# Reordering the instruction streams around the first layer norm and linear layer of a two-layer transformer kernel

### Which function is being tuned?

```python
x = layernorm(x + attn0(x))          # 32 heads of 16, 8 kv heads, causal softmax, out projection Wo
x = layernorm(x + x @ W.T + bias)    # W = q_scales * (q_vals - 128): the first linear layer
x = layernorm(x + attn1(x))          # 32 heads of 128, 8 kv heads, alibi with sqrt distance
x = layernorm(x + x @ w)             # w: int8 codes
```

### What was edited?

The arithmetic is unchanged; instructions move within their streams. Within VectorE's loop the low part of unit 12 moves to the head of iteration 13; the first norm's statistics move from the end of iteration 12 to behind unit 14's scaling, and its apply step from the end of iteration 13 into iteration 14, behind unit 13's low part; one low part of the linear layer's weight goes behind the apply step. On TensorE `values0(13)` goes ahead of the transposition of the normed tile. After the loop the second linear sum, its statistics and moments go ahead of the low part of the second tile's attention output (`out_lo(v, 1)`), and on GpSimd the second norm's rstd goes ahead of its piece of V0's low part (`chunk_lo("V0")`).

```diff
-        T_OUT, T_OUT_LO, T_WO, T_SUM, T_STATS, T_APPLY, T_X1 = 9, 10, 10, 12, 12, 13, 14
+        T_OUT, T_OUT_LO, T_WO, T_SUM, T_RSTD, T_X1 = 9, 10, 10, 12, 13, 14
...
             for n in range(FIRST1):
-                if n == T_APPLY:
+                if n == T_RSTD:
                     hold(pool, consts_set, 3)
                     norm_rstd(pool, LN["attn0", 0])
...
             add_bias(pool, 1, 0)
+            norm_rstd(pool, LN["ffn0", 0])
             chunk_lo("V0")
-            norm_rstd(pool, LN["ffn0", 0])
             chunk_lo("V1")
...
             for n in range(FIRST1):
+                if n == FIRST1 - 3:
+                    part_lo(v, parts_before(n) - 1)
                 if n + 2 < FIRST1:
                     unit_min(v, n + 2, 1)
                 if n + 1 < FIRST1:
                     unit_rec(v, n + 1)
-                if n == T_STATS + 1:
-                    norm_moments(v, LN["attn0", 0])
-                if n == FIRST1 - 3:
-                    part_lo(v, parts_before(n) - 1)
                 if n + 1 in NORM_DVE:
                     unit_norm_dve(v, n + 1)
-                if n == FIRST1 - 2:
-                    v.wait_ge(wf_hi, KC)
-                    nc.vector.tensor_tensor(Wl[1][:, KC - 1, :], qv[:, KC - 1, :].bitcast(F32),
-                                            Wh[1][:, KC - 1, :].bitcast(F32), ALU.subtract).then_inc(wf_lo_dve, 1)
+                if n == FIRST1 - 3:
+                    norm_stats(v, LN["attn0", 0])
+                    norm_moments(v, LN["attn0", 0])
                 if n == FIRST1 - 1:
                     x_turn_lo(v, X1_TURN[0])
                 if n and n != FIRST1 - 3:
                     part_lo(v, parts_before(n) - 1)
+                if n == FIRST1 - 2:
+                    norm_apply(v, LN["attn0", 0], 0)
+                    v.wait_ge(wf_hi, KC)
+                    nc.vector.tensor_tensor(Wl[1][:, KC - 1, :], qv[:, KC - 1, :].bitcast(F32),
+                                            Wh[1][:, KC - 1, :].bitcast(F32), ALU.subtract).then_inc(wf_lo_dve, 1)
...
-                if n == T_APPLY:
-                    norm_apply(v, LN["attn0", 0], 0)
-                if n == T_STATS:
-                    norm_stats(v, LN["attn0", 0])
...
             chunk_lo("V0", range(2))
-            out_lo(v, 1)
             linear_sum(v, 0, 1)
             linear_stats(v, 0, 1)
             norm_moments(v, LN["ffn0", 0])
+            out_lo(v, 1)
             chunk_lo("V0", range(2, KC))
...
                 if n == T_X1:
+                    values0(n - 1)
                     turn_x(X1_TURN[0], LN["attn0", 0])
...
             linear0(0, 0)
-            for n in range(FIRST1 - 3, FIRST1):
+            for n in range(FIRST1 - 2, FIRST1):
                 values0(n)
             linear0(0, 1)
```

### What did one profiled run look like?

One profiled execution on the slowest core, in us unless ns is written; L12 is line 12 of the kernel. 1 busy time (PEld: TensorE's weight loads), 2 busy tenths in 40 slices (PEclk: granted clock), 3 DMA queues, 4 the chain that ended last, 5 costly groups with the idle time before them and its releaser, 6 DMA issues. The chain is left out here.

```text
span 194.3 us, 3330 instructions; the slowest of 8 cores (191.7 to 194.3 us)
## 1 busy us (share of the span) xinstructions
PE 174.6 (90%) x1011; PEld 146.9 (76%) x1011; DVE 159.0 (82%) x416; ACT 138.3 (71%) x370; POOL 108.8 (56%) x84
## 2 busy tenths in 40 slices
PE   7599769999998897999998998999999999989950
PEld 5399658888875784887897987887888788866830
DVE  6365799988899899677699659999898999887373
ACT  6366899999999745455854676997888888973200
POOL 8155598989377743642370307395949394934001
PEclk9979999999999999999999999999999999999995
DMA  5991789999930006375546600847576736000001
GB/s 74 270 349 47 163 226 244 229 317 322 352 150 0 3 0 216 93 226 180 192 189 216 221 0 0 244 192 241 191 263 194 260 150 216 3 2 2 0 0 54
DMA packets 6721, 30.57 MB, mean 157 GB/s; under 512 B 944, under 2 KB 1968, under 8 KB 3760
## 3 DMA queue, kind: packets, MB, share of 16 engines
q1 hardware_dynamic: 6272, 29.90, 47.7%
q10 hardware_dynamic: 432, 0.46, 1.4%
HBM read 27.74 MB, written 0.26 MB: 144 GB/s over the span
## 5 line engine op out<-in xcount | busy, mean ns | idle before, releaser
L383 POOL TENSOR_TENSOR scores_sb<-scores_sb,rowrec 128x1024 f32<-128x1024 f32 (+1 forms) x23 | 38.8, 1687 | 38.6 <-DVE rowrec L373 29.6
L366 ACT ACTIVATE scores_sb<-scores_sb,rowmin 128x256 f32<-128x256 f32 (+1 forms) x96 | 44.6, 472 | 7.8 <-DVE rowmin L356 7.6
L560 DVE TENSOR_TENSOR Wl<-raw,Wh 128x512 fp32r<-128x512 f32 x54 | 48.7, 932 | 0.0
L567 POOL TENSOR_TENSOR Wl<-raw,Wh 128x512 fp32r<-128x512 f32 x26 | 39.0, 1512 | 13.4 <-ACT Wh L553 13.4
L553 ACT ACTIVATE Wh<-raw 128x512 fp32r<-128x512 f32 x80 | 44.8, 626 | 1.9 <-PE bank L1237 1.8
L356 DVE CUSTOM_DVE_ANT_0 scores_sb<-bank,tables 128x256 f32<-128x256 f32 (+1 forms) x96 | 31.8, 374 | 3.1 <-PE bank L1201 1.5
L428 DVE TENSOR_TENSOR PTl<-bank,PTh 128x512 fp32r<-128x512 f32 x40 | 26.7, 683 | 1.1 <-ACT PTh L424 0.9
L416 PE MATMUL bank<-first,scores_sb 128*128 128x128 f32 x160 | 23.1, 275 | 2.6 <-POOL scores_sb L383 2.4
L424 ACT ACTIVATE PTh<-bank 128x512 fp32r<-128x512 f32 x40 | 23.1, 595 | 3.3 <-PE bank L416 3.1
L416 PEld LDWEIGHTS bank<-first,scores_sb 128*128 128x128 f32 x160 | 18.3, 141 | 7.2 <-POOL scores_sb L383 3.8
L366 ACT ACTIVATION_READ_ACCUMULATOR scores_sb<-scores_sb,rowmin 128x1 f32 x96 | 18.9, 197 | 0.0
(11 more groups left out here) (150 smaller groups left out, 422.3 us busy)
## 6 DMA issues: line engine op xcount, KB each, us to landing
raw<-chunks_in SPq DMA_DIRECT2D x20, 1024.0 KB, 5.5
W0raw<-w_in SPq DMA_DIRECT2D x5, 256.0 KB, 7.9
wo<-wo_in SPq DMA_DIRECT2D x1, 1024.0 KB, 9.8
qv<-q_vals_in SPq DMA_DIRECT2D x1, 1024.0 KB, 8.1
qs<-q_scales_in SPq DMA_DIRECT2D x1, 1024.0 KB, 10.3
stacked<-terms_hi SPq DMA_DIRECT2D x4, 192.0 KB, 3.4
scores_sb<-xt_in SPq DMA_DIRECT2D x2, 256.0 KB, 7.4
stacked<-terms_hi SPq DMA_DIRECT2D x4, 128.0 KB, 3.0
```

The lines of the kernel that those rows point to most:

```text
L366: last = nc.scalar.activation(row, row, ACT.Exp, bias=rowmin[:, i, h:h + 1], scale=-1.0, accum_out=rowsum[:, i, h:h + 1])
L383: nc.gpsimd.tensor_tensor(view, view, scale, ALU.mult).then_inc(norm_done, 1)
L560: nc.vector.tensor_tensor(Wl[s][:, j, :], raw[(c - 2) % SLOTS][:, j, :], Wh[s][:, j, :].bitcast(F32), ALU.subtract).then_inc(w_lo_dve, 1)
L567: nc.gpsimd.tensor_tensor(Wl[s][:, j, :], raw[(c - 2) % SLOTS][:, j, :], Wh[s][:, j, :].bitcast(F32), ALU.subtract).then_inc(w_lo_pool, 1)
```

### How fast was the old version?

| what | us |
|---|---|
| time, median of 3 (lowest, highest) | 197.07 (195.97, 206.78) |
| the profiled execution: its own time | 196.13 |
| its span, on the slowest core (0) | 194.3 |
| busy over the span: PE, VectorE, ScalarE, GpSimd | 174.6, 159.0, 138.3, 108.8 |
| busy in 62 to 76 us (14 us): PE, VectorE | 11.47, 12.55 |
| low part of unit 12 (VectorE): start, duration | 61.43, 0.68 |
| first norm: sum, statistics, apply (VectorE): start | 58.94, 60.07, 62.63 |
| its rstd (GpSimd): start, duration | 61.80, 0.56 |
| high part of the normed, transposed own tile (ScalarE): start, duration | 63.95, 0.59 |
| linear layer: start of its halves | 65.20, 68.82 |
| second tile's out projection: start | 70.26 |
| second sum of the linear layer (VectorE): start | 70.97 |

### What was predicted before the run?

TensorE was taken as the bound from 60 to 75 us but for four short waits. The 196.4 us mean of three earlier times, less 0.8 from the earlier transposition and `values1(0)`, gave 195.6 us, range 194.5 to 197.2.

### What happened to the run time?

Run time went up by 1.2%.

The changed kernel takes 198.42 us (median of 7, 197.6 to 198.84) against 197.07 before. The ratio is 1.0125, 95% interval 1.0087 to 1.0162: slower by 1.25%, about 2.4 us. The prediction was 195.6 us (194.5 to 197.2). In some executions one die of the chip shows a lower clock and the time is some 5% longer (206.78 us in the table of the kernel before is one); the ratios here leave such executions out, so 1.0125 is not the quotient of the two medians.

The account below looks back on a forecast made before the run.

Parts of the forecast that it names:

- the step that a shift there reaches the end: Behind `values1(0)`: TensorE is busy nearly without a gap to 100 us, so the gain should reach the end.
- TensorE is the bound between 60 and 75 us, but for four short waits: Where the change acts: TensorE bounds except for waits of 0.81, 0.90, 0.58 and 0.78 us.
- the wait of 0.81 us for unit 12: Loop: unit 12's low part goes to about 60.1 us, ahead of its use, so this TensorE wait closes.
- Unit 13's values, which were to fill the gap: Loop, TensorE: three matmuls, 0.70 us, fill most of the roughly 0.9 us delay of the transposed tile's high part.
- The apply of the first norm comes about 0.9 us later, and the linear layer 0.3: Loop: apply at 63.6 instead of 62.63, linear layer's first half about 0.3 us later, second half ending some 0.4 earlier.
- The prediction's 0.87 us for a slow rstd: Slower case: the later first norm, with an rstd of 0.87 us, holds the linear layer over 1 us.
- GpSimd's next operations cost VectorE nothing: Both norms: the sum has no term for VectorE slowed by the GpSimd operation that follows each rstd.
- The second sum and its rstd come 0.8 to 0.9 us sooner: Second norm: sum ready about 70.1 instead of 70.97, rstd about 0.9 us earlier, transposition and `values1(0)` about 0.8 sooner.
- The way to a slower end that the prediction named: Later first norm holds the linear layer over 1 us and V0's late GpSimd piece holds `values1(0)`; slower: chance 0.03.
- Its 197.4 us: Whole kernel: the time forecast if the later first norm and V0's late GpSimd piece hold TensorE.

### Why was the prediction wrong?

It forecast a gain of 0.8 us; the kernel became 2.4 us slower (ratio 1.0125). From the start of the second layer's first product to the end both kernels take 119.0 us, so the step that a shift there reaches the end held, and the whole loss arises around the first norm and linear layer. Two terms that the sum put at nothing made it: TensorE's clock, which fell to half on four of eight cores, and three VectorE operations that became 0.4 to 1.0 us longer each beside GpSimd operations, most of a delay of 1.49 us that all cores share.

**The clock, on half of the cores.** With the new order TensorE waits 0.88, 0.55, 0.83 and, on seven of eight cores, 0.34 us within a few microseconds, ahead of the linear layer. On four of eight cores the granted clock then fell to 0.50, the lower level, and those cores began the second layer 1.5 to 2.4 us later than the four that kept 1.00; before the change one core of eight fell here. Over all profiled executions 10 of 24 cores with these waits fell, 2 of 16 with the loop as before, and none of 14 with unused matmuls in the waits: that filling the waits stops the fall is plain, that the new order brings more falls than the old rests on small counts. Nine unused matmuls in those waits (the filled kernel) brought the ratio from 1.0125 (interval 1.0087 to 1.0162) to 1.0042 (1.0001 to 1.0082). The metric is the slowest core: over the executions that the ratios use, its mean span is 194.35 us before, 196.60 changed and 195.40 filled, so filling takes away 1.20 of 2.25 us; the mean span of all cores is 192.85, 194.84 and 194.05, and filling takes away 0.79 of 1.99. On the slowest core the clock is thus about half of the loss or somewhat more, on the average core the smaller part; this is no exact split, as the filling also stops falls that the kernel before has. The prediction reckoned every matmul at full speed and did not ask what the waits do to the clock. The Trainium skill, in "TensorE: Matmul & The Clock Gate", section "What's actually happening", says that the gate is set "based on how busy the PE has been recently"; the trace agrees in part: PE was busy 2.05 of the 4 us around the fall on one core, and 3.58 in the filled kernel, which did not fall, but another core of the changed kernel was busy 1.88 of the same 4 us and kept 1.00.

**A delay of 1.49 us on every core.** Its steps, as the prediction put them:

- *TensorE is the bound between 60 and 75 us, but for four short waits.* This step failed. Between unit 11's transposition and the linear layer VectorE was busier than TensorE, before and after, and after the change the three waits ahead of the norm's transposition all end on a VectorE operation (stretches of core 0 before, and of core 0 after; length, busy PE, PEld, VectorE, ScalarE, GpSimd, then the clock and the DMA):

```profile
55.67:65.20 9.53, 7.71 (x49) 6.05 (x47) 8.91 (x33) 8.32 (x29) 7.76 (x8) 1.00 0.01 2
```

```profile
53.09:64.30 11.21, 8.63 (x52) 6.55 (x50) 9.81 (x32) 8.58 (x30) 8.36 (x8) 1.00 0.01 4
```

  VectorE was busy 8.91 of 9.53 us, TensorE 7.71. Moving one low part ahead in so full a stream pushes back what follows: the wait of 0.81 us for unit 12 closed, and others opened for unit 14's scaling (0.88), unit 13's low part (0.55) and the norm (0.83). Unit 13's values, which were to fill the gap, had to wait themselves.
- *The apply of the first norm comes about 0.9 us later, and the linear layer 0.3.* The apply began 1.5 us later (8.47 us after unit 11's transposition, 6.96 before) and ended 2.2 us later. Of this, 0.42 and 0.71 us come from two longer operations, unit 14's scaling ahead of it (1.10 us instead of 0.68) and the apply itself (1.25 instead of 0.54); by this sum it would end about 1.1 us later without them, so the forecast for VectorE's new order alone was near. The linear layer began 1.68 us later, not 0.3; three matmuls (0.70 us) that no longer stand between its halves gave part of that back, and its second half was 0.97 us late. The prediction's 0.87 us for a slow rstd belongs to the second norm; the first norm's took 0.56 us before and 0.55 after.
- *GpSimd's next operations cost VectorE nothing.* The sum holds no term for them. The prediction saw that GpSimd had held VectorE's two low parts of V0, and that these would fall from 2.38 to about 1.3 us; they took 1.28. It did not carry the same reading on: right behind each rstd GpSimd starts its next operation, and the apply that the rstd releases meets it; unit 14's scaling, too, came to lie beside a GpSimd operation. The two halves of the second apply took 1.70 us instead of 0.74, the first apply 1.25 instead of 0.54, and unit 14's scaling 1.10 instead of 0.68. With GpSimd held back until these were done, their lengths were 0.73, 0.55 and 0.69, and of the 1.48 us lost at the transposition of the second norm 1.17 came back; 0.45 was lost again behind it, as the second layer then waited for the piece of V0 that GpSimd had put off, so that 0.72 of 1.49 us was left as a gain. The Trainium skill, in "SBUF — State Buffer", section "Who interferes with whom", says that a VectorE instruction with two SBUF inputs contends with a GpSimd instruction that reads SBUF, and that the order of issue decides who blocks. The trace agrees for unit 14's scaling, which has two inputs: GpSimd's operation, begun first, ended at 60.70 us and VectorE's scaling at 61.24.
- *The second sum and its rstd come 0.8 to 0.9 us sooner.* This held: with only the moves behind the loop made, the rstd ended 3.66 us after the start of the linear layer's second half, 4.47 before; the out projection waited 0.16 us where 0.2 was forecast. But VectorE came to the apply only 0.44 us sooner, with two low parts still ahead of it in its stream, and the held apply took more than that back: with these moves alone the second layer began 0.53 us later.

The way to a slower end that the prediction named had one half right (the later norm held the linear layer by over 1 us, 1.68) and one wrong (GpSimd's piece of V0 did not come late, it sat beside the apply). Its 197.4 us has no term for the clock or for the longer operations.

What stays open: with GpSimd held apart, the first norm's transposition still came 1.38 us later than before, of which up to 0.37 us was a wait for the rstd behind GpSimd's held operation; how much of the rest is the later place of the norm no run tells. Why four cores fell and four with the same waits did not is open too. Nor was it tried to keep the clock up in the kernel before.

### What carries over to other kernels?

Before a wait of one engine is closed by moving an instruction in another's stream, add up how full that other stream is in the stretch: at 8.91 of 9.53 us there was little to hide the moved work behind, and the wait changed its place and its name. Look at what an engine does right after the operation that releases a successor: behind both rstds GpSimd's next instruction met VectorE's apply, at 0.7 and 1.0 us, and keeping the two apart gave 1.17 of 1.48 us back, at a price of 0.45 behind it. And several short waits of TensorE close together can have a price beside their length, so read the granted clock by stretch and by core before and after; where order can't close them, unused matmuls can hold the clock, as nine did here.

### What did the runs show of the hardware that was not expected?

The clock can fall without a long gap: no wait in the changed loop was over 0.88 us, and the granted clock still went to 0.50. Cores with the same stream and the same waits differed: four fell and four did not (2, 4, 6 and 7 kept 1.00). A core at 0.50 took 1.05 us for four matmuls that take 0.64 at 1.00. The two halves of the second apply, 0.73 to 0.74 us undisturbed, took 1.69 to 1.70 on all eight cores beside one GpSimd operation of 1.66 to 1.67 us, while the low parts read from PSUM kept their 0.65 to 0.69 us beside GpSimd's operations or not.
